# A four-layer graph network on one core: two more blocks of destinations by a dense matrix instead of gathered rows in two of its passes

## The chip, the cores and the metric

The kernel runs on one core of a Trainium2 chip. The metric is the device time of one execution in microseconds (us). Three runs of the kernel before took 3642.37, 3647.81 and 3657.47 us; the median is 3647.81 us.

## The reference

The input is a graph of 6250 nodes with 256 features each, and 106250 edges: 50000 random pairs, each in both directions, and a loop at every node, sorted by destination. Four layers follow each other, each added to its input and normalized:

```python
edge_index = jnp.stack([src, dst])
x = _layernorm(x + _L0_gnn_ref(x, edge_index, L0_gnn_weight, L0_gnn_attn_l, L0_gnn_attn_r), axis=-1)
x = _layernorm(x + _L1_gnn_ref(x, L1_gnn_W, edge_index), axis=-1)
x = _layernorm(x + _L2_gnn_ref(x, edge_index, edge_weight, L2_gnn_W1, L2_gnn_b1, L2_gnn_W2, L2_gnn_b2), axis=-1)
x = _layernorm(x + _L3_gnn_ref(x, L3_gnn_W, edge_index), axis=-1)
```

The second of them, L1, multiplies by a 256x256 matrix and sums, for each destination, the rows of its sources, scaled by the degrees. The third, L2, does this twice, with the edge weights, a bias and a ReLU each time:

```python
def gcn_layer(x, row, col, w, W, b, n):
    x = x @ W
    deg = jax.ops.segment_sum(w, col, num_segments=n)
    dinv = jnp.where(deg > 0, jax.lax.rsqrt(deg), jnp.zeros((), x.dtype))
    norm = dinv[row] * w * dinv[col]
    out = jax.ops.segment_sum(norm[:, None] * x[row], col, num_segments=n)
    return out + b
```

The fourth, L3, sums along the edges the other way round. All is float32.

## The kernel before

The 6250 nodes are 49 blocks of 128 rows, the last one shorter. After the first layer, which needs two gathers for each block only, there are four passes over the edges. Pass 1 is L1, passes 2 and 3 are the two halves of L2, and the last pass is L3. Before each pass a table of rows (`T` in HBM, also kept in SBUF as `H` or `H4`) is computed from the result of the one before: a block that is complete is turned (L2364, L2365: two transposes), multiplied by the weights (L2391, L2392), scaled and stored.

A block of destinations is summed in one of two ways.

A **gathered** block has 18 chunks of 128 edges (`NC`). For a chunk GpSimd issues one indirect DMA (L2785) that brings 128 rows of the table into one of seven slots `Gs`. In passes 2 and 3 ScalarE then scales the rows by the edge weights into the upper part `R` (L2179, `weighted_rows`), VectorE makes the one-hot `Mr` of the destinations (L1694) and the rest of the rows that the rounding of `R` lost (L1701), and TensorE adds both parts with one matmul of 512 columns (L2656). In pass 1 it is a float32 matmul of 257 columns (L2654).

A **dense** block in passes 2 and 3 is summed from a matrix of weights between its 128 destinations and all 6250 sources: 49 float32 matmuls of 256 columns (L2606, called units), whose stationary side `aw` SyncE loads from the matrix `AW` in HBM, seven units in one load of 448 KB (L2810), four loads deep. The other side are the rows `H` in SBUF. A unit is two records in the trace.

`ND` says how many blocks are dense in each pass: the last 22 of the 49. `NB0` and `NBW`, the number of gathered ones, are 27, so passes 2 and 3 have 27 x 18 = 486 chunks and 22 x 49 = 1078 units each. On TensorE the units are spread evenly between the chunks (`dense_of`): some (`LEAD`) before the first chunk, then mostly two between two chunks. `AHEAD` of pass 3 says how many of its units may run before the first chunk of pass 3, while its table is on its way out to HBM and back.

The matrix `AW` is built during pass 1, beside its 774 chunks, together with the counts `AT` that the last pass uses. For each of the 49 blocks, in the order `BORDER`, its edges are sorted by the half of a source block that they come from (L2497 to L2513) and expanded by one-hots into counts (L2527). For a block from `NBW` on, they are also expanded with the weights, in three bfloat16 parts: VectorE weights the one-hots of two parts (L1886), ScalarE those of the third (L2234), TensorE adds six matmuls for each of the 26 positions (L2556, `weigh`), ScalarE copies 13 pieces to `awp` (L2265) and SyncE stores them. `PACE` gives each block its share of the 774 chunks: a weighted block counts 17.9, a plain one 11.5, one of the six of `D1` 14.4. `D1` are blocks that pass 1 itself sums from counts (L2584); the change leaves them.

The work of the passes is written out by hand: `follow_pass`, `build_steps` and `behind` give each step the chunk behind which it is issued, on VectorE, ScalarE and TensorE apart, and each engine runs its list in order. `KEYS_AT` and `hots_behind` only place buffers on top of others in SBUF: the integers of the last pass lie over rows of the blocks from `KEYS_AT` on, and blocks between `KEYS_AT` and `NB0` wait in pass 3's table for a flag (`bad4`) that says those integers have been read.

Of the kernel before, what the change touches and what calls it, by code (L numbers as in the profile page):

```python
# [15 lines left out]
P = 128  # L16
# [7 lines left out]
NK = NBK * NC  # L24
NPR = 25
NPOS = NPR + 1
ND = {2: 22, 3: 22}
NB0 = {p: NBK - n for p, n in ND.items()}
DN0 = {2: 0, 3: ND[2] * 7, 4: (ND[2] + ND[3]) * 7}
NDW = max(ND.values())  # L30
NBW = NBK - NDW
# [6 lines left out]
NM1, HOT_AHEAD = 7, 4  # L38
CB, NB = 2, 4
NBT = (NPOS + CB - 1) // CB  # L40
AHEAD, LEAD, SLACK = {2: 6, 3: 26}, {2: 42, 3: 49}, {2: 10, 3: 24}
TAIL = 2
EPS = 1e-5
NG, NM, NX = 7, 4, 4
# [20 lines left out]
NG4, NM4, NR4 = 7, 3, 3  # L65
SELF = NCOL + NOWN
CAST_PARTS = [(0, 3), (3, 5), (5, 7)]
KEYS_AT = 11
NAW, NR = 4, 3
RINGS, HOTS = {2: 5, 3: 7}, {2: 8, 3: 10}  # L70
ROWS_BEFORE, HOTS_BEFORE, SUMS_LATER = {2: 3, 3: 4}, {1: HOT_AHEAD, 2: 2, 3: 3}, {2: 3, 3: 4}
# [198 lines left out]
def chunks_of(p):  # L270

    return (len(GB1) if p == 1 else NB0[p]) * NC


def dense_of(p, k):

    return min(ND[p] * NBK, LEAD[p] + k * (ND[p] * NBK - LEAD[p]) // (chunks_of(p) - SLACK[p]))

# [256 lines left out]
def head_steps():  # L535
# [3 lines left out]
    end = chunks_of(3)  # L539
    k0 = min(k for k in range(end) if dense_of(3, k) >= ND[3] * NBK) + 2  # L540
    there = {b: d + 1 for d, (kind, b) in FOLLOW[3][1] if kind == "table"}
# [304 lines left out]
def program(nc, a, out):  # L846
# [6 lines left out]
    with ExitStack() as ctx:  # L853
# [8 lines left out]
        def tiles(stack):  # L862
            return lambda n, s, d=F32: stack.enter_context(nc.sbuf_tensor(n, s, d))
# [3 lines left out]
        sb = tiles(whole)  # L867
# [17 lines left out]
        sb = tiles(last)  # L885
# [8 lines left out]
        sb = tiles(passes)  # L894
        H = sb("H", [P, NBK, D])
        rows4 = ExitStack()
        sb = tiles(rows4)
# [4 lines left out]
        sb = tiles(early)  # L902
# [23 lines left out]
        sb = tiles(late)  # L926
        first_rows_ = sb("first_rows_", [P, KEYS_AT, D])
        keyS = sb("keyS", [P, EC], I32)
# [3 lines left out]
        sb = tiles(passes)  # L932
# [49 lines left out]
        def hots_behind(name, dtype):  # L982

            edges = ExitStack()
            t_ = tiles(edges)(name, [P, NBK, NC], dtype)
            edges.close()
            sb(f"{name}_kept", [P, NBW, NC], dtype)
            Mr.extend([sb(f"Mr{len(Mr) + i}", [P, P], F32R) for i in range(3)])
            sb(f"{name}_rest", [P, 16])
            return t_  # L990

        idx = hots_behind("idx", U32)
        dlo = sb("dlo", [P, NBK, NC])
        wD = hots_behind("wD", F32)
        iot, ident, ones = sb("iot", [P, P]), sb("ident", [P, P]), sb("ones", [P, P])
        pid = sb("pid", [P, 1])
# [22 lines left out]
        sb = tiles(fourth)  # L1019
        key4, idx4 = sb("key4", [P, NMP, 2, SELF + 1]), sb("idx4", [P, NMP, 2, NCOL + NOWN], U32)  # L1020
        degrees_ = ExitStack()
        sb = tiles(degrees_)
# [7 lines left out]
        sb = tiles(fourth)  # L1030
# [4 lines left out]
        sb = tiles(passes)  # L1035
# [154 lines left out]
        def built(w):  # L1190

            for i in range(4):
                w.wait_ge(s_ap[i], 16 * len(range(i, NBK * (NKEPT - 1), 4)))
            for i in range(2):
                w.wait_ge(s_af[i], 16 * len(range(i, NBK, 2)))
            for i in range(3):
                w.wait_ge(s_wp[i], 16 * len(range(i, NDW * NSG, 3)))
            w.wait_ge(s_pc, len(PAIR_COUNT))
            w.wait_ge(s_wg, len(WEIGH_COUNT))
            w.wait_ge(s_cc, len(COUNT_COUNT))  # L1200
            w.wait_ge(s_cf, NC1 * len(D1))
            w.wait_ge(s_u1, NC1 * len(D1))
            w.wait_ge(s_v, at["bad"])
# [837 lines left out]
        def scalar(e):  # L2041
# [25 lines left out]
            def table(p, b):  # L2067
# [15 lines left out]
                elif p == 3:  # L2083
                    built(w)
                    w.wait_ge(s_v, at["bad4"] if KEYS_AT <= b < NB0[2] or b >= NBK - 6 else 0)
                    rows_, d_ = H4[:, b, :], d2
# [266 lines left out]
        def tensor(e):  # L2353
# [235 lines left out]
            def unit(p, u):  # L2589
# [5 lines left out]
                if s_ == 0:  # L2595
                    if d >= 2:
                        w.wait_ge(s_v, at["bias", b - 2] if p == 3 else at["sum", 2, b - 2])
                    elif p == 3:
                        w.wait_ge(s_v, at["sum", 2, NBK - 2 + (d - ND[2]) % 2])
                    else:  # L2600
# [404 lines left out]
```

## Time and profile before

| | |
|---|---|
| median of three runs | 3647.81 us |
| the profiled execution | 3647.33 us, its span 3645.4 us |
| mean granted clock of TensorE | 0.947 |
| TensorE matmuls busy | 3187.3 us (87%) |
| VectorE, ScalarE, GpSimd busy | 65%, 48%, 63% |
| chain that ended last | TensorE 72%, VectorE 9%, issue 7%, ScalarE 4% |
| DMA | 688.50 MB, 188 GB/s from and to HBM |

Busy time is the time in which an engine has at least one instruction running; a matmul's end is modelled, so matmuls that follow each other overlap. The chain of waits goes back from the last instruction to what released each one, and so splits the span over the work that could not have been shorter without the end coming sooner. In a group of instructions the number behind x is how many there are, then their busy time and the mean of one, then the idle time of the engine just before them and what ended most of it. The passes are told apart by the first and last start of their chunks: L2654 runs from 252.5 to 1526.8 us, L2656 from 1554.8 to 3077.8 us.

### The profile page before, as it was taken

The page shows a single profiled execution, that of the slowest core. Times are in us where ns is not written, and L with a number is a line of the kernel's source. Part 1 is how long each engine was busy: PE and PEld are TensorE (multiplying, and loading weights), DVE is VectorE, ACT ScalarE, POOL GpSimd, SP SyncE. Part 2 cuts the span into 40 slices and gives each one's busy share as a digit, 9 for nine tenths or more (in the row PEclk, how much of TensorE's full clock was granted, in tenths as well). Part 3 has the DMA queues.
Part 4 walks back from the last instruction along what each step waited for, and adds up shares of the span by engine and source line. Part 5 has one row for each costly group of instructions (what it writes and reads, how often), then busy time and mean ns, then how long its engine had stood idle before and what let it go on. Part 6 is the DMA issues. An engine that isn't in the chain of part 4 may idle for free.

```text
span 3645.4 us, 58440 instructions
## 1 busy us (share of the span) xinstructions
PE 3187.3 (87%) x18853; PEld 2566.0 (70%) x18853; DVE 2374.8 (65%) x8623; ACT 1749.0 (48%) x4661; POOL 2286.3 (63%) x2215
## 2 busy tenths in 40 slices
PE   5787988888979888788999898999988999989997
PEld 5666777676757666576777777777777776777776
DVE  5766777777767777466666665455555556566666
ACT  3556666666656666433333333333333334444443
POOL 5536666666666666566666666566666664566664
PEclk8988989999999999999999999999999999999999
DMA  5346666666656667765656565556666666656564
GB/s 178 99 146 185 206 193 191 208 189 193 210 173 204 205 188 226 243 186 173 185 179 191 179 189 176 180 187 195 192 185 191 197 191 210 229 191 196 189 198 131
DMA packets 328177, 688.50 MB, mean 189 GB/s; under 512 B 64022, under 2 KB 168924, under 8 KB 326970
## 3 DMA queue, kind: packets, MB, share of 16 engines
q1 hardware_dynamic: 215102, 392.17, 32.2%
q0 software_dynamic: 103952, 284.41, 27.2%
q10 hardware_dynamic: 8812, 8.11, 0.7%
q8 instruction: 154, 2.52, 0.3%
q14 instruction: 157, 1.29, 0.1%
HBM read 506.51 MB, written 177.95 MB: 188 GB/s over the span
## 4 chain that ended last, share of the span: by engine, by line
PE 72%; DVE 9%; issue 7%; ACT 4%; another core or an unknown queue 3%; DMA 3%; POOL 1%; SPq 0%; ACTq 0%; DVEq 0%
PE PS L2606 25%; PE PS L2711 8%; PE PS L2654 7%; PE PS L2656 6%; PE PS L2556 4%; PE PS L2584 3%; PE PS L2527 3%; PE PS L2391 3%; PE PS L2696 2%; PE PS L2392 2%; DMA Gs<-T,idx 1%; PE PS L2513 1%; DVE soh L1882 1%; PE PS L2364 1%
## 5 line engine op out<-in xcount | busy, mean ns | idle before, releaser
L2785 POOL DMA_INDIRECT Gs<-T,idx x1746 | 1837.0, 1052 | 991.4 <-issue 339.7
L2606 PE MATMUL PS<-H,aw 128*128 128x256 f32 x4312 | 1150.3, 392 | 64.1 <-issue 56.2
L2606 PEld LDWEIGHTS PS<-H,aw 128*128 128x128 f32 x4312 | 829.0, 196 | 214.3 <-issue 92.1
L2179 ACT ACTIVATE R<-Gs,wD 128x256 fp32r<-128x256 f32 x972 | 466.6, 504 | 910.5 <-PE PS L2656 460.7
L1701 DVE SCALAR_TENSOR_TENSOR R<-Gs,wD,R 128x256 fp32r<-128x256 f32 x972 | 467.0, 480 | 618.0 <-ACT R L2179 315.7
L2656 PE MATMUL PS<-R,Mr 128*128 128x512 f32 x972 | 573.6, 592 | 24.1 <-issue 10.5
L2654 PE MATMUL PS<-Gs,M 128*128 128x257 f32 x1548 | 510.0, 414 | 13.8 <-DMA Gs<-T,idx 7.5
L2799 POOL DMA_INDIRECT G<-T,idx x312 | 323.8, 1038 | 223.8 <-DVE Mr L2014 75.1
L2711 PE MATMUL PS<-HH,cr 128*128 128x512 f32 x1617 | 439.4, 399 | 3.4 <-DVE cr L1971 3.0
L2711 PEld LDWEIGHTS PS<-HH,cr 128*128 128x128 f32 x1617 | 311.0, 193 | 73.5 <-DVE cr L1971 4.3
L2556 PEld LDWEIGHTS PS<-wdoh,soh 128*128 128x128 bf16 x3432 | 242.3, 100 | 136.9 <-issue 33.8
L2556 PE MATMUL PS<-wdoh,soh 128*128 128x128 bf16 x3432 | 285.8, 226 | 51.6 <-issue 14.3
L2246 ACT CAST atp<-PS 128x512 bf16<-128x512 f32 (+1 forms) x441 | 247.9, 567 | 164.0 <-PE PS L2527 96.8
L2654 PEld LDWEIGHTS PS<-Gs,M 128*128 128x128 f32 x1548 | 272.8, 202 | 40.1 <-DMA Gs<-T,idx 10.8
L2527 PE MATMUL PS<-soh,doh 128*128 128x256 bf16 x931 | 221.8, 284 | 88.9 <-issue 44.4
L1694 DVE TENSOR_SCALAR Mr<-iot,dlo 128x128 fp32r<-128x128 f32 x972 | 284.8, 294 | 0.0
L1690 DVE TENSOR_SCALAR M<-iot,dlo 128x128 f32<-128x128 f32 x774 | 221.7, 288 | 69.1 <-PE PS L2654 59.7
L2328 ACT CAST R<-G 128x256 fp32r<-128x256 f32 x312 | 124.0, 404 | 258.8 <-PE PS L2696 185.9
L1882 DVE TENSOR_TENSOR soh<-iob,clf 128x512 bf16<-128x512 bf16 (+1 forms) x595 | 242.4, 407 | 0.1
L2656 PEld LDWEIGHTS PS<-R,Mr 128*128 128x128 f32 x972 | 190.7, 196 | 65.1 <-issue 21.9
L1881 DVE TENSOR_TENSOR doh<-irepD,clb 128x256 bf16<-128x256 bf16 (+1 forms) x595 | 170.2, 286 | 87.8 <-PE PS L2542 37.4
L2265 ACT COPY awp<-PS 128x512 f32<-128x512 f32 (+1 forms) x286 | 162.7, 569 | 130.4 <-PE PS L2556 88.1
(337 smaller groups left out, 4762.7 us busy)
## 6 DMA issues: line engine op xcount, KB each, us to landing
aw<-AW SPq DMA_DIRECT2D x308, 448.0 KB
AW<-awp SPq DMA_DIRECT2D x264, 256.0 KB
AT<-atp SPq DMA_DIRECT2D x392, 128.0 KB
br<-AT SPq DMA_DIRECT2D x56, 896.0 KB
Gs<-T,idx POOLq DMA_INDIRECT x1746
AT<-atf SPq DMA_DIRECT2D x49, 256.0 KB
T<-H SPq DMA_DIRECT2D x96, 128.0 KB
cr<-AT SPq DMA_DIRECT2D x7, 1024.0 KB
```

Source lines behind the costliest of these rows:

```text
L1694: ins = e.tensor_scalar(Mr[hot][:, :], iot[:, :], dlo[:, b, c:c + 1], None, ALU.is_equal)
L1701: done(e.scalar_tensor_tensor(out=both[:, D:2 * D], in0=G[slot][:, 0:D], scalar=wD[:, b, c:c + 1], in1=both[:, 0:D].bitcast(F32), op0=ALU. ...
L1882: done(e.tensor_tensor(twos(soh[n_ % NB][:, 0:g, :]), twos(iob[:, :].unsqueeze(1).to_broadcast([P, g, D])), clf[j][:, j0:j0 + g, :].unsque ...
L2179: e.activation(R[at_][:, 0:D], G[slot][:, 0:D], ACT.Copy, scale=wD[:, k // NC, k % NC:k % NC + 1]).then_inc(s_rw, 1)
L2527: ins = e.matmul(ps, d_, s_, start=j != own + 1, stop=True)
L2556: ins = e.matmul(ps[:, h * P:(h + 1) * P], soh[n_ % NB][:, q, h * P:(h + 1) * P], wdoh[n_ % NB][:, t, :, q], start=j != own + 1 and h == 0 ...
L2606: ins = e.matmul(ps, aw[n_ % NAW][:, s_ % 7, :], rows_in(p)[:, s_, :], start=s_ == 0, stop=s_ == NBK - 1)
L2654: e.matmul(ps, M[m % NM1][:, :], G[slot][:, 0:D + 1], start=c == 0, stop=c == NC - 1).then_inc(s_mm, 1)
L2656: e.matmul(ps, Mr[HOTS_AT[m][0]][:, :], R[ROWS_AT[m][0]][:, :], start=c == 0, stop=c == NC - 1).then_inc(s_mm, 1)
L2711: ins = e.matmul(bank4(s)[:, :], cr[(j + 1) % 2][:, bb, (s % 4) * P:(s % 4 + 1) * P], HH[:, :, b, :], start=b == 0, stop=b == NBK - 1)
L2785: e.indirect_dma_start(G[slot][:, 0:D], None, TAB[p][0:N, :], bass.IndirectOffsetOnAxis(ap=idx[:, block_of(p, k), k % NC:k % NC + 1], axis ...
L2799: e.indirect_dma_start(G4[:, n_ % NG4, :], None, TAB[4][0:N, :], bass.IndirectOffsetOnAxis(ap=idx4[:, s_ // 2, s_ % 2, c:c + 1], axis=0)). ...
```

## The change

Two blocks, 25 and 26, are dense in passes 2 and 3 instead of gathered: `ND` is 24, and `NB0`, `NBW`, `DN0`, `NDW`, `BORDER`, `PACE` and the loops over them follow from it. The other three edits keep the buffers apart: `AHEAD` of pass 3 from 26 to 24 units, `KEYS_AT` from 11 to 9, and the remainder of the space behind `idx` and `wD` from 16 to 48 numbers.

```diff
-ND = {2: 22, 3: 22}
+ND = {2: 24, 3: 24}
 NB0 = {p: NBK - n for p, n in ND.items()}
...
-AHEAD, LEAD, SLACK = {2: 6, 3: 26}, {2: 42, 3: 49}, {2: 10, 3: 24}
+AHEAD, LEAD, SLACK = {2: 6, 3: 24}, {2: 42, 3: 49}, {2: 10, 3: 24}
...
-KEYS_AT = 11
+KEYS_AT = 9
...
-            sb(f"{name}_rest", [P, 16])
+            sb(f"{name}_rest", [P, 48])
```

Over the whole program TensorE gets 392 more records of L2606 (196 units), 312 more of L2556 and 72 fewer of L2656; GpSimd 72 fewer gathers; ScalarE 72 fewer of L2179, 52 more of L2234 and 26 more of L2265; VectorE 72 fewer each of L1694 and L1701 and 26 more of L1886; SyncE 28 more loads and 26 more stores.

On TensorE in the middle of pass 3, from its 100th chunk on, there stood before (`R` are the gathered rows, `aw` the dense matrix):

```order
L2656 MATMUL PS<-R,Mr 128x512
L2606 MATMUL PS<-H,aw 128x256 x2
L2656 MATMUL PS<-R,Mr 128x512
L2606 MATMUL PS<-H,aw 128x256 x2
L2656 MATMUL PS<-R,Mr 128x512
L2391 MATMUL PS<-W,xT 128x256
L2392 MATMUL PS<-W,xT 128x256
L2606 MATMUL PS<-H,aw 128x256 x3
L2656 MATMUL PS<-R,Mr 128x512
L2606 MATMUL PS<-H,aw 128x256 x2
```

In this order x2 counts units; the trace has two records for each. From the same chunk on there now stands:

```order
L2656 MATMUL PS<-R,Mr 128x512
L2606 MATMUL PS<-H,aw 128x256 x3
L2656 MATMUL PS<-R,Mr 128x512
L2606 MATMUL PS<-H,aw 128x256 x3
L2656 MATMUL PS<-R,Mr 128x512
L2391 MATMUL PS<-W,xT 128x256
L2392 MATMUL PS<-W,xT 128x256
L2606 MATMUL PS<-H,aw 128x256 x2
L2656 MATMUL PS<-R,Mr 128x512
L2606 MATMUL PS<-H,aw 128x256 x3
```

Three units between two chunks are now as frequent as two, where two were the rule.

On TensorE where pass 2 ends and pass 3 begins, from the last chunk of pass 2 to the first of pass 3, there stood before (`hb` is the last block's result, `xT` its turned form, from which the last rows of pass 3's table come):

```order
L2656 MATMUL PS<-R,Mr 128x512
L2606 MATMUL PS<-H,aw 128x256 x6
L2364 MATMUL PS<-ident,hb 128x128
L2365 MATMUL PS<-ident,hb 128x128
L2391 MATMUL PS<-Wt,xT 128x256
L2392 MATMUL PS<-Wt,xT 128x256
L2606 MATMUL PS<-H,aw 128x256 x23
L2656 MATMUL PS<-R,Mr 128x512
```

There now stands:

```order
L2656 MATMUL PS<-R,Mr 128x512
L2606 MATMUL PS<-H,aw 128x256 x4
L2364 MATMUL PS<-ident,hb 128x128
L2365 MATMUL PS<-ident,hb 128x128
L2391 MATMUL PS<-Wt,xT 128x256
L2392 MATMUL PS<-Wt,xT 128x256
L2606 MATMUL PS<-H,aw 128x256 x25
L2656 MATMUL PS<-R,Mr 128x512
```

Two units moved from ahead of the last product to behind it.

On TensorE in pass 1, from its 149th chunk on, where block 5 of `D1` was built before (`clb` and `doh` belong to its counts):

```order
L2654 MATMUL PS<-Gs,M 128x257
L2538 MATMUL PS<-clb,doh 128x3
L2542 MATMUL PS<-doh,soh 128x128 x2
L2527 MATMUL PS<-soh,doh 128x256 x2
L2513 MATMUL PS<-OHP,S 128x130 x2
L2654 MATMUL PS<-Gs,M 128x257
```

From the same chunk on there now stands the building of a weighted block (`wdoh` are the weighted one-hots):

```order
L2654 MATMUL PS<-Gs,M 128x257
L2556 MATMUL PS<-wdoh,soh 128x128 x6
L2527 MATMUL PS<-soh,doh 128x256 x2
L2513 MATMUL PS<-OHP,S 128x130 x2
L2654 MATMUL PS<-Gs,M 128x257
```

Weighted and other blocks now alternate strictly in `BORDER`, 24 against 25, and each gets a slightly smaller share of the chunks.

## Rows read from the trace of the kernel before

**Rows 1.** Busy time by stretch: start:end, length, each engine, clock, DMA.

```profile
core 0: us, PE busy (x) PEld busy (x) DVE busy (x) ACT busy (x) POOL busy (x), PEclk, DMA share, GB/s
245.00:1530.00 1285.00, 1090.87 (x8887) 859.66 (x8887) 941.83 (x3866) 803.86 (x2462) 840.75 (x774) 0.94 0.64 199
1530.00:2300.00 770.00, 695.22 (x3718) 565.10 (x3719) 475.96 (x1630) 271.41 (x617) 506.05 (x481) 0.96 0.60 183
2300.00:3078.00 778.00, 707.23 (x3031) 583.64 (x3029) 435.85 (x1596) 304.03 (x730) 491.17 (x493) 0.95 0.60 188
```

**Rows 2.** Chain of waits, both passes, 1530 to 3078 us, by line.

```profile
by line: PE PS L2606 58.6%; PE PS L2656 14.7%; issue 7.8%; PE PS L2391 3.0%; PE PS L2392 2.7%; another core or an unknown queue 2.5%; PE PS L2577 1.6%; ACT R L2179 1.3%; DVE R L1701 1.1%; DMA Gs<-T,idx 1.1%; PE PS L2364 0.9%; PE PS L2365 0.
```

**Rows 3.** Chain in order of time, 2300 to 2350 us: start, length, what.

```profile
2325.23 10.20 PE PS L2606 x46
2335.42 0.24 PE PS L2656
...
2338.72 0.24 PE PS L2656
2338.96 0.86 PE PS L2606 x4
2339.82 0.23 PE PS L2656
2340.06 1.29 PE PS L2606 x6
```

**Rows 4.** Groups of instructions, 1530 to 3078 us.

```profile
L2606 PE MATMUL PS<-H,aw 128*128 128x256 f32 x4312 | 1150.3, 392 | 64.1 <-issue 56.2 <-DMA aw<-AW 6.0 <-ACT H L2091 0.6
L2785 POOL DMA_INDIRECT Gs<-T,idx x972 | 995.7, 1024 | 542.1 <-issue 185.4 <-DVE Mr L1694 143.6 <-DVE R L1701 74.7
...
L1701 DVE SCALAR_TENSOR_TENSOR R<-Gs,wD,R 128x256 fp32r<-128x256 f32 x972 | 467.0, 480 | 618.0 <-ACT R L2179 315.7 <-issue 299.8
L2179 ACT ACTIVATE R<-Gs,wD 128x256 fp32r<-128x256 f32 x972 | 466.6, 504 | 910.5 <-PE PS L2656 460.7 <-DMA Gs<-T,idx 192.4 <-remote 178.2
```

**Rows 5.** Instructions in order of time, 2636 to 2656 us: start, length, what.

```profile
2638.19 14.91 SPq L2810 DMA_DIRECT2D aw<-AW  x3
...
2649.47 0.95 POOL L2785 DMA_INDIRECT Gs<-T,idx  x1 [0.30 <-DVE Mr L1694]
2652.67 0.51 ACT L2179 ACTIVATE R<-Gs,wD 128x256 fp32r<-128x256 f32 x1 [5.12 <-remote]
...
2653.58 0.45 PE L2364 MATMUL PS<-ident,X 128*128 128x128 f32 x1 [6.88 <-ACT xT L2059]
```

**Rows 6.** TensorE's waits, 1530 to 3078 us: total, times, longest.

```profile
PE PS L2606 <- issue: 56.2, 88, 2.4
PE PS L2364 <- ACT xT L2059: 21.3, 6, 6.9
PE PS L2391 <- ACT H L2091: 18.8, 6, 6.2
...
PE PS L2656 <- DVE R L1701: 8.0, 8, 3.7
...
PE PS L2606 <- DMA aw<-AW: 6.0, 2, 3.1
```

**Rows 7.** Chain in order of time, 1200 to 1210 us.

```profile
1207.25 0.69 PE PS L2556 x12
```

**Rows 8.** Groups of instructions, pass 1, 260 to 1525 us, shapes apart.

```profile
L2234 ACT ACTIVATE wdoh<-doh,clw 128x128 bf16<-128x128 bf16 x572 | 210.0, 440 | 1.5 <-DVE OHP L1860 0.8 <-DVE rq L1293 0.7
...
L2265 ACT COPY awp<-PS 128x512 f32<-128x512 f32 x264 | 154.5, 585 | 117.5 <-PE PS L2556 80.6 <-remote 21.0 <-issue 8.5
L1886 DVE TENSOR_TENSOR wdoh<-doh,clb 128x512 bf16<-128x512 bf16 x286 | 119.0, 416 | 0.0
```

**Rows 9.** Sums over seven stretches of weighted, then of plain blocks, pass 1.

```profile
sum 241.00, PE 201.34 PEld 160.63 DVE 186.75 ACT 168.19 POOL 155.68; mean PE 28.76 PEld 22.95 DVE 26.68 ACT 24.03 POOL 22.24
...
sum 116.40, PE 104.23 PEld 80.75 DVE 77.89 ACT 60.75 POOL 82.51; mean PE 14.89 PEld 11.54 DVE 11.13 ACT 8.68 POOL 11.79
```

## The prediction

> **What bounds the kernel now.** I read the stretches first [rows 1]: graph pass 1 runs from 245 to 1530 us, pass 2 to 2300, pass 3 to 3078, the last pass to the end. In passes 2 and 3 TensorE is busy for 695 of 770 and 707 of 778 us, VectorE, ScalarE and GpSimd for 35 to 66%. A busy TensorE need not be the bound, since the ends of its matmuls are modelled; so I read the chain of waits next. Over the 1548 us of both passes, 58.6% of the chain are the matmuls of the dense blocks (L2606) and 14.7% those of the gathered ones (L2656) [rows 2]. In order of time [rows 3] the two simply alternate: 0.23 us for a gathered chunk, 0.86 us for the four records of two dense units, 1.29 us for six, nothing between them. Where 46 records stand together they take 10.20 us, which is 0.44 us for a unit of two records.
>
> From the shares: 58.6% of 1548 us is 907 us, over 2156 units 0.421 us each. 14.7% is 228 us, over 972 chunks 0.234 us each. A gathered block (18 chunks) thus costs TensorE 4.2 us, a dense block (49 units) 20.6 us. What a chunk costs the others is larger, a gather 1.02 us on GpSimd, 0.50 on ScalarE, 0.48 on VectorE [rows 4], but these lie beside TensorE.
>
> TensorE does wait at times. GpSimd issues its gathers one behind the other with 0.30 us between two of 0.95, so 1.25 us apart at best [rows 5]. In the same rows three loads of the dense matrix (SyncE, 14.91 us) are on their way when ScalarE stands 5.12 us for a gather to land, and a transpose of TensorE 6.88 us behind it. TensorE's own list of waits is short, though [rows 6]: 56.2 us of "issue" before dense matmuls, 21.3 and 18.8 us before the transposes and products that follow a block, 8.0 us for rows, 6.0 us for a load of the dense matrix.
>
> **The change part by part.** *Units and chunks.* Two blocks in each of two passes change sides: 4 x 49 = 196 units come and 4 x 18 = 72 chunks go. Units: 196 x 0.421 = +82.5 us. Chunks: 72 x 0.234 = -16.9 us. Both stand on the chain, so their sum, +65.6 us, is the core of the forecast. Turns and products that follow a block stay 49 in each pass. The work taken from VectorE (72 x 0.48 for rows and as many one-hots), ScalarE (72 x 0.50) and GpSimd (72 x 1.02) lay under TensorE and gives nothing by itself.
>
> *Issue.* 7.8% of the chain, 121 us, is "issue". Of it 56.2 us stand before dense matmuls [rows 6], 0.026 us a unit. 196 units bring +5 us; the ends are 0 and the same share of all 121 us (196 of 2156), +11.
>
> *Waits for gathered rows.* "Another core or an unknown queue", ScalarE's and VectorE's steps on the rows and the gathers themselves are 2.5 + 1.3 + 1.1 + 1.1 = 6.0% of the chain [rows 2], 93 us. This can only shrink, by 7% with the number of chunks (-7 us) at the least and by all of it (-93) at the most. A reason for more than 7%: between two follow-ups TensorE now needs 0.234 + 2.22 x 0.421 = 1.17 us for a chunk with its units (1078 units for 486 chunks), less than the 1.25 us in which GpSimd issues one; with 2.61 units for each of 450 chunks it needs 1.33 us, and the gathers keep up. A reason against all of it: the long stall of [rows 5] is a landing that takes long beside matrix loads, and of these there are 28 more. I take a third, -30 us.
>
> *Building the matrix in pass 1.* Two more blocks are expanded with weights. That is 2 x 26 x 6 = 312 small matmuls (L2556); twelve in a row take 0.69 us on the chain [rows 7], so 312 x 0.0575 = +17.9 us on TensorE. Beside them stand 52 ScalarE steps of 0.440 and 26 copies of about 0.585 us (38 us), and 26 VectorE steps of 0.416 (11 us) [rows 8]. By the chunks that `PACE` gives a block, seven stretches in which a weighted one is built take 241.0 us, 34.4 each; seven of plain blocks 116.4, 16.6 each [rows 9]. The difference, 17.8 us, is an upper end of 36 us for two blocks, but the weighted stretches hold some 19 chunks against 12 and the 774 chunks of the pass stay as they are. Seven chunks at 1.25 us apart are 8.8 us, which leaves 9.0 a block, 18 for both. In a weighted stretch VectorE is at 77%, TensorE 84%, ScalarE 70%, so no engine hides it all. I take +22 us, with ends of 10 (TensorE's part half hidden) and 36.
>
> *Loads, stores, small edits.* 28 more loads of 448 KB and 26 more stores against 72 gathers of 128 KB fewer: near even in bytes, at a DMA share of 0.60 [rows 1], and a load held TensorE for 6.0 us in all: nothing, with +3 us as the bad end. Between passes 2 and 3 the units run early fall from 26 to 24, but 25 instead of 23 then stand behind the last product; the chain shows that 23 (10.20 us) already cover the table's way out and back, as a chunk follows at once [rows 3]. Nothing, at worst the 0.86 us of two units. Blocks 9 and 10 now wait for the flag `bad4` too, but by the program's order they are summed some 80 chunks after it is set: nothing.
>
> Sum: 82.5 - 16.9 + 5 - 30 + 22 = +62.6 us. The profiled execution took 3647.33 us (its span is 3645.4), half a microsecond under the median of 3647.81, so the forecast is 3710 us for either. The ends add up to 82.5 - 16.9 - 93 + 10 = -17 and 82.5 - 16.9 + 11 - 7 + 36 + 4 = +110.
>
> One rule speaks against this reading. In the two passes the weight loads are busy for 565.10 + 583.64 = 1148.7 of 1548 us, 74% [rows 1]. The Trainium skill (Perfetto Trace Analysis, "Identifying the Most-Contended Engine") says that a busy share of matmuls is a poor measure of how near TensorE is to its limit and that one should look at its weight loads' busy share instead; by it a quarter of the passes would be free and the added units would fit into it. The trace disagrees in the stretches of [rows 3], where loads lie under matmuls that follow each other without a gap; by its rule the outcome is the third rival below.
>
> **The rivals.** *The waits for rows go almost whole.* For it: the 1.17 against 1.25 us above. Against: only 8.0 us of TensorE's waits are for rows directly [rows 6]. Then 82.5 - 16.9 + 5 - 85 + 18 = +4 us: 3651, no change. Chance 0.10.
>
> *The new work costs its full price.* The waits only fall by 7 us, since loads and gathers still collide, and pass 1 pays 36 us as VectorE and ScalarE have little room in a weighted stretch: 82.5 - 16.9 + 11 - 7 + 36 = +106, 3753. For it: [rows 9]; against: the chunks that move between stretches. Chance 0.18.
>
> *The gathers set the pace.* If the time of a chunk, 1548 / 972 = 1.59 us, were that of the path from GpSimd through ScalarE and VectorE, and the units filled holes, 72 chunks fewer would save 114.7 us, with pass 1 -93: 3555, faster. It decides as soon as TensorE stands before most chunks with its units done. For it: GpSimd, with 996 us of gathers [rows 4] and 0.30 us behind each, is taken for over 80% of the time. Against: the gapless alternation [rows 3], and ScalarE waits 460.7 us for TensorE to free a place for rows [rows 4], so rows are ahead of TensorE. Chance 0.06.
>
> **How the numbers follow.** The forecast has 0.66, its own range being 3685 to 3745 (the waits between -7 and -50, pass 1 between 14 and 30). 3710 is the predicted time. For 8 in 10 the range takes in most of the dear rival and some of the way to the second: 3674 to 3755. About 0.5%, 18 us, is what a measurement can tell from no change. Slower by more holds the forecast, the dear case and a little of the first rival: 0.88. Within: 0.07. Faster: 0.05.
>
> **What would show it.** Passes 2 and 3 together should take some 1590 us, with 4704 records of L2606 at 0.42 us for two on the chain and 900 chunks at 0.23; the chain's waits for rows should fall from 93 to about 60 us; pass 1 should end near 1552 instead of 1530. The forecast is wrong if the alternation of L2656 and L2606 shows shorter pieces than before, if the two passes together stay below 1550 us, or if pass 1 grows by over 40 us. That the units are not added would show in the count of L2606.

## The result, and the profile after

The changed kernel took 3571.86 us (median of 10 runs, 3563.19 to 3586.70), beside 3646.94 us (10 runs) for the kernel before on the same chip. The ratio is 0.9794, with an interval of 0.9773 to 0.9815: 75 us faster. The prediction was 3710 us, slower, with a range of 3674 to 3755; it was wrong in sign.

| | before | after |
|---|---|---|
| span of the profiled execution | 3645.4 us | 3561.7 us |
| last chunk of pass 1 starts at | 1526.8 us | 1529.7 us |
| from there to the last chunk of pass 3 | 1551.0 us | 1466.6 us |
| rest | 567.6 us | 565.4 us |

All of the gain lies in passes 2 and 3. The busy time by stretch of the changed kernel, the same columns as [rows 1]:

```profile
core 0: us, PE busy (x) PEld busy (x) DVE busy (x) ACT busy (x) POOL busy (x), PEclk, DMA share, GB/s
245.00:1530.00 1285.00, 1096.33 (x9193) 870.41 (x9193) 953.20 (x3891) 827.84 (x2540) 839.18 (x773) 0.95 0.65 200
1530.00:2265.00 735.00, 699.97 (x3874) 585.50 (x3874) 455.35 (x1568) 256.42 (x583) 467.64 (x445) 0.99 0.65 201
2265.00:2997.00 732.00, 705.69 (x3202) 599.28 (x3200) 413.26 (x1523) 288.43 (x696) 453.51 (x457) 0.99 0.64 203
```

TensorE did 196 units more and was busy for 1405.7 us in both passes, 1402.5 before: its busy time did not grow although its work did. GpSimd was busy for 921 us, 997 before. TensorE's granted clock rose from 0.96 and 0.95 to 0.99. The DMA moved bytes at 201 and 203 GB/s instead of 183 and 188.

The chain of waits over both passes, 1530 to 2997 us, by line, beside [rows 2]:

```profile
by line: PE PS L2606 69.2%; PE PS L2656 14.8%; PE PS L2391 3.2%; PE PS L2392 2.9%; issue 2.5%; PE PS L2577 1.6%; PE PS L2364 0.9%; DMA aw<-AW 0.8%; PE PS L2365 0.7%; another core or an unknown queue 0.5%; DMA Gs<-T,idx 0.5%; DMA T<-tst 0.4%
```

L2606 now has 69.2% of 1467 us, 1015 us, against 907: 108 us more for 196 units. But "issue" fell from 121 to 37 us, "another core or an unknown queue" from 39 to 7, the gathers' landing from 17 to 7, and ScalarE's and VectorE's steps on the rows are below the last item shown.

The groups of instructions in the same stretch (count, busy time, mean ns, idle time before them and what ended it), beside [rows 4]:

```profile
L2606 PE MATMUL PS<-H,aw 128*128 128x256 f32 x4704 | 1181.0, 383 | 23.8 <-issue 12.8 <-DMA aw<-AW 9.2 <-ACT H L2091 0.6
L2785 POOL DMA_INDIRECT Gs<-T,idx x900 | 919.6, 1022 | 537.7 <-issue 179.1 <-DVE Mr L1694 123.9 <-DVE R L1701 78.6
...
L2179 ACT ACTIVATE R<-Gs,wD 128x256 fp32r<-128x256 f32 x900 | 435.0, 504 | 868.7 <-PE PS L2656 559.1 <-issue 129.8 <-DMA Gs<-T,idx 119.2
```

TensorE stood 23.8 us before units, 64.1 before. ScalarE waits longer for TensorE to free a place for rows, 559.1 us against 460.7, and shorter for rows to land, 119.2 against 192.4: rows are further ahead of their use. GpSimd's line hardly changed but for its count: 1022 ns each, and about as long idle, 537.7 us for 900 gathers after 542.1 for 972.

**What that line says of the bound.** In no profile here do two gathers of GpSimd stand less than 0.30 us apart [rows 5], and that time is not counted as busy. So before the change GpSimd was taken for 995.7 + 972 x 0.30 = 1287 of 1548 us, 83%, and stood for the other 250 us, 17% (19.2 and 17.4 of them for the two tables). After, it stood for 537.7 - 900 x 0.30 = 268 us. My reading after the result: GpSimd's issue set the time over 83% of the passes, TensorE over the other 17%. By this reading a gather costs (1.024 + 0.30) x 0.83 = 1.10 us and a unit only 0.421 x 0.17 = 0.07 us. These two prices were not on record before the first runs: what was expected of `more_units` and `fewer_gathers` is a good deal wider, and the shares stand on record first with `only_pass2`. The rival is the prediction's: TensorE's own work sets the time and the gain is from elsewhere. The experiments were made to tell these apart; where a time is given for both passes, it is counted as in the table, in one profiled execution each.

### The profile page after: what moved, and what is told of

The parts are those of the page before. It is cut to its first block, busy times and chain, and to the rows that moved or that the text cites. A ratio compares the mean times of both kernels' runs of the same rounds, so it can differ in the third digit from the quotient of the medians.

```text
span 3561.7 us, 59560 instructions
## 1 busy us (share of the span) xinstructions
PE 3199.9 (90%) x19485; PEld 2609.1 (73%) x19485; DVE 2343.4 (66%) x8515; ACT 1742.0 (49%) x4671; POOL 2211.5 (62%) x2143
## 3 DMA queue, kind: packets, MB, share of 16 engines
q14 instruction: 157, 1.29, 0.1%
## 4 chain that ended last, share of the span: by engine, by line
PE 77%; DVE 10%; issue 4%; ACT 3%; another core or an unknown queue 2%; DMA 2%; POOL 0%; SPq 0%; ACTq 0%; DVEq 0%
PE PS L2606 29%; PE PS L2711 9%; PE PS L2654 7%; PE PS L2656 6%; PE PS L2556 5%; PE PS L2584 3%; PE PS L2527 3%; PE PS L2696 3%; PE PS L2391 2%; PE PS L2392 2%; DVE soh L1882 1%; DVE M L1690 1%; PE PS L2513 1%; PE PS L2364 1%
## 5 line engine op out<-in xcount | busy, mean ns | idle before, releaser
L2785 POOL DMA_INDIRECT Gs<-T,idx x1674 | 1760.4, 1052 | 989.0 <-issue 328.6
L2606 PE MATMUL PS<-H,aw 128*128 128x256 f32 x4704 | 1181.0, 383 | 23.8 <-issue 12.8
L2606 PEld LDWEIGHTS PS<-H,aw 128*128 128x128 f32 x4704 | 884.9, 191 | 160.1 <-issue 34.4
L2179 ACT ACTIVATE R<-Gs,wD 128x256 fp32r<-128x256 f32 x900 | 435.0, 504 | 868.7 <-PE PS L2656 559.1
L1701 DVE SCALAR_TENSOR_TENSOR R<-Gs,wD,R 128x256 fp32r<-128x256 f32 x900 | 433.5, 482 | 571.1 <-ACT R L2179 293.8
L2656 PE MATMUL PS<-R,Mr 128*128 128x512 f32 x900 | 520.8, 581 | 7.5 <-issue 5.0
L2556 PEld LDWEIGHTS PS<-wdoh,soh 128*128 128x128 bf16 x3744 | 260.2, 100 | 166.2 <-issue 38.4
L2556 PE MATMUL PS<-wdoh,soh 128*128 128x128 bf16 x3744 | 307.8, 225 | 72.0 <-ACT wdoh L2234 24.4
L2654 PEld LDWEIGHTS PS<-Gs,M 128*128 128x128 f32 x1548 | 268.2, 198 | 32.3 <-issue 7.2
L1694 DVE TENSOR_SCALAR Mr<-iot,dlo 128x128 fp32r<-128x128 f32 x900 | 263.3, 294 | 0.1
L2265 ACT COPY awp<-PS 128x512 f32<-128x512 f32 (+1 forms) x312 | 176.6, 570 | 134.3 <-PE PS L2556 86.2
L2234 ACT ACTIVATE wdoh<-doh,clw 128x128 bf16<-128x128 bf16 x624 | 228.7, 440 | 0.0
```

The lines of the kernel that those rows point to most:

```text
L1694: ins = e.tensor_scalar(Mr[hot][:, :], iot[:, :], dlo[:, b, c:c + 1], None, ALU.is_equal)
L1701: done(e.scalar_tensor_tensor(out=both[:, D:2 * D], in0=G[slot][:, 0:D], scalar=wD[:, b, c:c + 1], in1=both[:, 0:D].bitcast(F32), op0=ALU. ...
L2179: e.activation(R[at_][:, 0:D], G[slot][:, 0:D], ACT.Copy, scale=wD[:, k // NC, k % NC:k % NC + 1]).then_inc(s_rw, 1)
L2556: ins = e.matmul(ps[:, h * P:(h + 1) * P], soh[n_ % NB][:, q, h * P:(h + 1) * P], wdoh[n_ % NB][:, t, :, q], start=j != own + 1 and h == 0 ...
L2606: ins = e.matmul(ps, aw[n_ % NAW][:, s_ % 7, :], rows_in(p)[:, s_, :], start=s_ == 0, stop=s_ == NBK - 1)
L2654: e.matmul(ps, M[m % NM1][:, :], G[slot][:, 0:D + 1], start=c == 0, stop=c == NC - 1).then_inc(s_mm, 1)
```

## Experiments: which engine sets the pace

**More units, as many gathers** (`more_units`). TensorE repeats 99 units in each pass of the kernel before.

```diff
-                ins = e.matmul(ps, aw[n_ % NAW][:, s_ % 7, :], rows_in(p)[:, s_, :], start=s_ == 0, stop=s_ == NBK - 1)
+                for _ in range(1 + (s_ % (9 + 2 * (d % 2)) == 5)):
+                    ins = e.matmul(ps, aw[n_ % NAW][:, s_ % 7, :], rows_in(p)[:, s_, :], start=s_ == 0, stop=s_ == NBK - 1)
```

> The kernel before, in which TensorE computes 99 of the 1078 dense units of each of passes 2 and 3 twice (198 in all, so those blocks' sums are wrong); gathers, loads and all other engines' work stay. Theory (the gathers set the pace: TensorE's waits are a reserve that longer units between chunks eat up): the two passes grow by 0 to 35 us, not by 198 x 0.421 = 83 us. Rival (TensorE's own work bounds the passes, and the change gains elsewhere): +70 to +95 us.

Measured: ratio 1.0037 (1.0014 to 1.0059), 13.5 us more for 198 units, 0.07 us each (0.03 to 0.11 by the interval); the passes took 1564.7 us, 14 more. The groups of this kernel from 1534 to 3099 us (its L2607 is L2606, its L2786 the gathers):

```profile
L2607 PE MATMUL PS<-H,aw 128*128 128x256 f32 x4708 | 1217.0, 387 | 32.3 <-issue 25.2 <-DMA aw<-AW 5.3 <-ACT H L2091 0.6
L2786 POOL DMA_INDIRECT Gs<-T,idx x972 | 1001.9, 1031 | 552.7 <-issue 186.4 <-DVE Mr L1694 145.3 <-DVE R L1701 93.7
```

The count rose by 396 records and TensorE's idle time before them fell from 64.1 to 32.3 us. GpSimd stood 552.7 - 972 x 0.30 = 261 us, 250 before. The units went into time in which TensorE had been waiting or running slowly. The prediction's price, 83 us, is refuted.

**Fewer gathers, as many units** (`fewer_gathers`). The other way round: 37 gathers of each pass are left out, every 13th, and nothing else (the counts that say which gather has landed follow).

```diff
+                    if pass_gather(p, k) in LEFT_OUT:
+                        continue
                     e.indirect_dma_start(G[slot][:, 0:D], None, TAB[p][0:N, :],
```

> The kernel before, in which GpSimd leaves out the gather of every 13th chunk of passes 2 and 3 (37 in each, 74 in all; those chunks use rows already in their slot, so their sums are wrong); ScalarE, VectorE and TensorE do all their work as before. Theory (the gathers set the pace): 74 x 1.25 us = 92 us at most, so -55 to -95 us in the two passes. Rival (the gain of the change comes from work taken off VectorE, ScalarE or TensorE, or from TensorE's order alone): between -15 and +5 us.

Measured: ratio 0.9777 (0.9732 to 0.9821), 81 us less, 1.10 us for each gather (0.88 to 1.32 by the interval; the medians lie 75 us apart, 1.01 each); the passes took 1476.4 us, 75 less. That it meets the reading's 1.10 to the last digit is luck. ScalarE, VectorE and TensorE had as much to do as before. The gathers are work that the prediction held for hidden. The chain of this kernel over both passes, 1536 to 3013 us:

```profile
by line: PE PS L2607 53.1%; PE PS L2657 13.6%; issue 5.5%; another core or an unknown queue 4.7%; DMA Gs<-T,idx 3.4%; PE PS L2392 3.1%; PE PS L2393 2.7%; DVE R L1702 2.5%; ACT R L2180 1.9%; PE PS L2578 1.6%; DVE Mr L1695 1.3%; PE PS L2365 0
```

This is the line that corrects the method. The same 4312 records of the units have 53.1% of 1477 us here, 784 us, and 907 us in [rows 2]. A share of this chain is therefore not a price: 123 us of units went from it when only gathers were taken away.

**Both at once.** The two edits above in one kernel.

> Both edits of the two kernels run with it: 198 units computed twice and 74 gathers left out, the kernel before otherwise. Theory (gathers set the pace): the waits go and the added units then cost most of their price, so about as the changed kernel plus its 72 chunks on TensorE (17 us), less pass 1: -80 to -40 us against before. Rival (TensorE bounds, gathers free): +60 to +85 us.

Measured: ratio 0.9818 (0.9774 to 0.9861), 66.5 us less; the passes took 1490.5 us, 61 less. The two effects add: -81 and +13.5 make -68. Even with 74 gathers fewer, 198 units cost 14 us in the profiles. What this kernel lacks of the changed one is the building in pass 1, the 28 loads more, and that the chunks leave ScalarE, VectorE and TensorE.

**The change in one pass alone.** `ND` is 24 in one pass and 22 in the other (`only_pass2`, `only_pass3`); 24 matrices are built for either, and `AHEAD` and `KEYS_AT` are those of the changed kernel.

```diff
-ND = {2: 22, 3: 22}
+ND = {2: 24, 3: 22}
```

> 24 dense blocks in pass 2, 22 in pass 3 (24 matrices are built in pass 1 for either). Theory (over some 84% of the passes, where no gather waits for a slot, GpSimd sets the time, over the other 16% TensorE): 36 x 1.33 x 0.84 = -40 us and +98 x 0.421 x 0.16 = +7 us, so pass 2 about -33 us (between -20 and -50), pass 3 within 10 us of before, pass 1 +3 to +15. Rival (the gain is in the seam between the passes or in one pass's order of steps): the pass that is changed alone gains nothing, or all 80 us.

> 22 dense blocks in pass 2, 24 in pass 3. By the same theory pass 3 about -33 us (-20 to -50), pass 2 within 10 us of before; the rival as for the change in pass 2 alone.

Measured: 0.9918 (0.9886 to 0.9949) and 0.9892 (0.9839 to 0.9945), 30 and 39 us less, building included (26 and 24 by the medians). Both ran on a chip on which the kernel before took 3592.77 us, and of which there is no profile of the kernel before, so their passes are compared with each other. By stretch, first the kernel with 24 in pass 2:

```profile
1504.00:2264.00 760.00, 735.30 (x4045) 616.73 (x4044) 467.73 (x1608) 269.43 (x608) 481.37 (x458) 0.99 0.67 203
2264.00:3001.00 737.00, 663.31 (x2873) 550.18 (x2871) 423.25 (x1554) 294.65 (x706) 476.58 (x480) 0.95 0.61 189
```

and the one with 24 in pass 3:

```profile
1516.00:2328.00 812.00, 735.59 (x3885) 596.62 (x3884) 489.83 (x1682) 282.15 (x643) 523.13 (x493) 0.96 0.62 187
2328.00:3012.00 684.00, 665.44 (x3030) 566.36 (x3029) 398.94 (x1481) 277.35 (x671) 442.05 (x444) 0.99 0.66 207
```

Pass 2 takes 760 us instead of 812, pass 3 684 instead of 737: some 52 us each, past the upper end of 50 that was expected, and well past the 33 that the two shares gave. So the shares name the engine, and their prices fall short here. Each change alone saves time, and the two savings together about make that of the whole change; so the gain isn't in the seam between the passes or in one of them. The clock goes with it: 0.99 in the changed pass, 0.95 or 0.96 in the other.

## Experiments: what about the gathers costs the time

**Narrow rows, narrow loads** (`narrow_rows`, `narrow_loads`). A gather's price could be the landing of its 128 KB, or the loads of the matrix could delay that landing, as [rows 5] suggested. The bytes of either are cut in the kernel before, not their number.

```diff
-                    e.indirect_dma_start(G[slot][:, 0:D], None, TAB[p][0:N, :],
+                    few = D if p == 1 or k < NG else 32
+                    e.indirect_dma_start(G[slot][:, 0:few], None, TAB[p][0:N, :].rearrange("n (a d) -> (n a) d", d=few),
```

```diff
-                dma(aw[i % NAW][:, :, :].rearrange("p s d -> p (s d)"),
-                    AW[NB0[p] - NBW + n_ // 7, :, (n_ % 7) * 7 * P:(n_ % 7 + 1) * 7 * P], s_la[i % NAW])
+                wide = 7 * P if i < NAW else P
+                dma(aw[i % NAW][:, :, :].rearrange("p s d -> p (s d)")[:, 0:wide],
+                    AW[NB0[p] - NBW + n_ // 7, :, (n_ % 7) * 7 * P:(n_ % 7) * 7 * P + wide], s_la[i % NAW])
```

> The kernel before, in which every gather of passes 2 and 3 (but the first seven of each) brings 32 numbers for each of its 128 rows instead of 256: as many gathers and as many rows, an eighth of the bytes (sums are wrong). Theory (what sets the pace is GpSimd's issue, 1.25 us from one gather to the next): the two passes change by -25 to +5 us. Rival (what sets it is how long the rows take to land): -50 us or more.

> The kernel before, in which the loads of the dense matrix (but the first four) bring one of their seven units: as many loads, a seventh of their bytes (sums are wrong). Theory (GpSimd's issue sets the pace): -30 to +5 us in the two passes. Rival (matrix loads beside the gathers delay the rows' landing, and that is the lost time): -50 to -100 us.

Measured: 0.9995 (0.9966 to 1.0024) and 0.9992 (0.9964 to 1.0020): no change. Both passes by stretch, of narrow rows and of narrow loads:

```profile
1533.00:3087.00 1554.00, 1395.54 (x6748) 1148.52 (x6748) 911.87 (x3235) 575.41 (x1348) 988.75 (x973) 0.95 0.41 115
```

```profile
1525.00:3076.00 1551.00, 1404.07 (x6747) 1148.44 (x6747) 910.55 (x3236) 576.49 (x1349) 1000.37 (x973) 0.95 0.37 109
```

The last two columns show that the traffic did fall, from 0.60 and 186 GB/s to 0.41 and 115, and to 0.37 and 109. The time and GpSimd's busy 988.75 and 1000.37 us stayed. So it is not the bytes, of the rows or of the loads, that a gather's price comes from. That it comes from the issue is what is left, and it fits the pauses below.

**A slot less.** In the changed kernel one of the seven slots is put out of use.

```diff
-                w.wait_ge(s_v, at["low", m])
+                w.wait_ge(s_v, at["low", m + 1])
```

> The changed kernel, in which a gather of passes 2 and 3 waits until the chunk six places ahead of it has left its slot, not seven: one slot of the ring is out of use. If the slots are what lets GpSimd run ahead while the others do what follows a block: +20 to +90 us in the two passes, with GpSimd's time behind closed slots (242 us for 138 gathers) up by as much. If only the number of gathers counts and slots are plenty: within 8 us.

Measured: 0.9790 (0.9752 to 0.9828) of before, 3571.97 us, about the changed kernel's ratio (0.9794); the passes took 1458.2 us. The gathers from 1538 to 2996 us:

```profile
L2785 POOL DMA_INDIRECT Gs<-T,idx x900 | 918.0, 1020 | 527.6 <-issue 171.0 <-DVE Mr L1694 134.7 <-DVE R L1701 72.6
```

GpSimd stands for 527.6 - 900 x 0.30 = 258 us, no longer than with seven. My idea that the change works by a thicker cushion of rows in the slots falls: six slots do as well as seven.

**GpSimd held up.** In the kernel before, GpSimd pauses ahead of every 8th gather.

```diff
+                    if p > 1 and k % 8 == 7:
+                        landed, count = gather_of(pass_gather(p, k - 1))
+                        w.wait_ge(s_g[landed], count)
```

> The kernel before, in which GpSimd ahead of every 8th gather of passes 2 and 3 waits until the gather before it has landed (some 1 to 2 us, 120 times). It asks about the stretches in which TensorE issues its records 0.5 to 1.6 us apart with no wait in the trace (149 such gaps, 45 clusters, in the kernel before; they begin when GpSimd has issued a median of 13 gathers without a stop). If long unbroken rows of gathers cause them: under 60 gaps. If they come where rows run short: 149 or more, as rows come later still. In time, gathers setting the pace: +60 to +160 us in the passes, less up to 80 us if the gaps go.

Measured: 1.027 (1.0222 to 1.0318), 97 us more. GpSimd's waits from 1500 to 3139 us:

```profile
POOL Gs L2788 <- DMA Gs<-T,idx: 89.9, 24, 5.2
```

Summed from its gaps between gathers, GpSimd stood some 111 us longer than in the first profile of before, which is from another chip (364 against 253 us, each gap less 0.30), and most of that arrived at the end. On the other question, TensorE's slow stretches, see the last section.

## Experiments: where TensorE takes over, and the price of building

**26 dense blocks.** The two more use a matrix that is there, so pass 1 is that of the changed kernel. `AHEAD` of pass 3 and `KEYS_AT` go on as in the change, to 22 and 7.

```diff
-ND = {2: 24, 3: 24}
+ND = {2: 26, 3: 26}
...
-NDW = max(ND.values())
+NDW = 24
...
-                    AW[NB0[p] - NBW + n_ // 7, :, (n_ % 7) * 7 * P:(n_ % 7 + 1) * 7 * P], s_la[i % NAW])
+                    AW[max(0, NB0[p] - NBW + n_ // 7), :, (n_ % 7) * 7 * P:(n_ % 7 + 1) * 7 * P], s_la[i % NAW])
```

> The changed kernel with 26 dense and 23 gathered blocks in passes 2 and 3; pass 1 still builds 24 matrices, and the two blocks more read one that is there already (their sums are wrong). Against the changed kernel, gathers setting the pace throughout: 72 x 1.25 = -90 us. By the two limits together: TensorE's own steps, 1355 us after, would come to some 1421 of the 1466 us, so only -45 to 0 us are left. By the prediction's prices (units on the path): +55 to +66 us.

Measured: 0.9807 (0.9770 to 0.9844) of before, about as the changed kernel (0.9794); the passes took 1477.9 us, 11 more. That lies just above the -45 to 0 that two limits were to give: TensorE is at its limit, and its limit is a little higher than I had worked out. The groups from 1532 to 3010 us:

```profile
L2606 PE MATMUL PS<-H,aw 128*128 128x256 f32 x5096 | 1247.1, 382 | 11.2 <-DMA aw<-AW 7.5 <-issue 2.9 <-ACT H L2091 0.6
...
L2785 POOL DMA_INDIRECT Gs<-T,idx x828 | 798.0, 964 | 669.9 <-DVE Mr L1694 266.2 <-DVE R L1701 110.3 <-DVE big L1711 91.5
```

Here GpSimd stands for 669.9 - 828 x 0.30 = 422 us, where the kernels above without a pause stand for 240 to 282, and TensorE's waits for "issue" before units are down to 2.9 us. And the stretch of both passes of this kernel:

```profile
1532.00:3010.00 1478.00, 1456.58 (x7390) 1243.02 (x7390) 841.13 (x2927) 529.34 (x1192) 799.47 (x829) 0.99 0.66 202
```

TensorE is busy for 1456.58 of 1478 us. This is what a bound by TensorE looks like in this kernel; [rows 1], with 1402 of 1548, was not it.

**25 dense blocks, built and used.**

```diff
-ND = {2: 22, 3: 22}
+ND = {2: 25, 3: 25}
...
-    dense = {(2 * d + 1) * NBK // (2 * NDW): NBW + d for d in range(NDW)}
+    dense = {i: NBW + d for d, i in enumerate(sorted([*range(1, NBK, 2), 44]))}
```

The other three edits follow the change's (23 units ahead, keys at 8, a remainder of 66).

> 25 dense blocks in passes 2 and 3, 24 gathered, all 25 matrices built in pass 1 (weighted blocks at every odd place of its order and at place 44). By the two limits: GpSimd's time falls by 36 x 1.33 us = 48, of which some 40 count; TensorE's limit is that of 26 dense blocks (1478 us for both passes, measured) less one block in each, 33 us: 1445. So passes 2 and 3 at about 1445 us, 21 less than the changed kernel (between 0 and -35), pass 1 +3 to +12: against the changed kernel -30 to +10 us. By gathers alone: -40 us in the passes. By the prediction's prices: +28 us.

Measured: 0.9781 (0.9736 to 0.9827) on the chip of 3592.77 us. The passes took 1445.6 us, where the two limits gave 1445; as the limit of TensorE was measured on a slower chip (3651.35 us for the kernel before), so close a hit is luck. Its distance to the changed kernel needed one chip for both; on another chip it ran again, beside the kernels before and after:

> 25 dense and 24 gathered blocks, as before on another chip. Two limits: -20 us in passes 2 and 3 against the changed kernel, +3 to +12 us in pass 1, so 0.990 to 0.999 of the changed kernel. If 24 were already where TensorE takes over: 1.000 to 1.010.

> The kernel before unchanged, for a profile on the same chip as the three runs beside it (chips differ: the kernel before took 3592.77 us on the one of the last four runs and 3647 to 3654 us on the others). Ratio 1.000 within 0.003.

> The changed kernel unchanged: 0.975 to 0.985 of before; passes 2 and 3 together 65 to 90 us shorter than in the profile of before taken beside it, with under half of its gaps of 0.5 to 1.6 us between TensorE's records (149 and 41 in the first two profiles).

Measured: before 0.9996 (0.9982 to 1.0011), after 0.9775 (0.9749 to 0.9801), 25 blocks 0.9740 (0.9715 to 0.9765). The passes took 1557.2, 1464.5 and 1451.2 us. So the change repeats, 93 us in the passes, and the 25th block gives them another 13. Of these, pass 1 (8 us later) and the last pass (7 us longer) take back more in the profile; in the medians it is 3566.33 against 3574.73 us. The two intervals overlap, so 25 is not shown to be faster than 24. Its gathers, 1538 to 2989 us:

```profile
L2785 POOL DMA_INDIRECT Gs<-T,idx x864 | 852.0, 986 | 581.2 <-DVE Mr L1694 169.4 <-issue 141.6 <-DVE R L1701 92.5
```

GpSimd already stands for 581.2 - 864 x 0.30 = 322 us: TensorE takes over somewhere between 24 and 26 blocks.

**Building 24 matrices, using 22.** The buffers follow, as two blocks are gathered whose matrix is built.

```diff
-NDW = max(ND.values())
+NDW = 24
```

> The kernel before, in which the matrix of 24 blocks is built in pass 1, but passes 2 and 3 use 22 of them: the price of building two more by itself. By the trace after, in which the last chunk of pass 1 starts 3 us later: 0 to +8 us. By the prediction's term: +22 us, between +10 and +36.

> 24 matrices built in pass 1, 22 used, timed more closely than the first time (+13.5 us, 5 to 22): by that measurement +8 to +18 us against before, by the first profile of the changed kernel (last chunk of pass 1 3 us later) 0 to +8, by the prediction +22.

Measured: 1.0037 (1.0014 to 1.0061), then 1.0018 (0.9998 to 1.0039): 13.5 and 6.6 us. The last chunk of pass 1 starts 6 us later than in the profile of before taken beside the second. Some of the price lies behind pass 1: GpSimd's wait for the first table, from 1538 to 1610 us in the second of these kernels,

```profile
POOL Gs L2785 <- DMA T<-tst: 30.3, 1, 30.3
```

is 28.4 us in the changed kernel, and 19.2 and 21.0 in the two profiles of the one before. The last matrices seem to go out ahead of that table; no run shows that by itself.

## Why the prediction was wrong

*Units and chunks, +65.6 us.* The counts were right, and so is a unit's price while TensorE sets the time: with 26 blocks the chain gives 0.43 us each. The step that failed is to put this price on the path: "Both stand on the chain". I took the chain's shares for it, 83 us for 196 units, and `more_units` shows 0.07 us each, 14 for 198. The prediction's own sign of being wrong came in: the passes, forecast at some 1590 us, took 1467, below its 1550.

*"The work taken from VectorE, ScalarE and GpSimd lay under TensorE and gives nothing by itself."* This is the sentence that turned the sign. The price of 0 for a gather is the term that failed most: 74 gathers alone are worth 81 us. The number was at hand: 1.02 us busy [rows 4] and 0.30 between two [rows 5] make 83% of the passes, beside a TensorE of 91% whose busy time was stretched.

*Issue, +5 us, and waits for gathered rows, -30 us.* Both were taken as parts of the chain that scale with counts. Issue before units fell from 56.2 to 12.8 us, and the waits from 93 us to 26 at most (two items of 0.5%, and two that stand below the last one shown, 0.4%). The prediction named the right reason, 1.17 us for a chunk on TensorE against 1.25 on GpSimd, and then let it change the waits by a third only. By the runs it decides which engine sets the time.

*Building, +22 us.* Too large: 6.6 and 13.5 us measured, one below its range of 10 to 36 and one inside. Which engine took the 312 small matmuls in without loss, no run shows.

*Loads, small edits, 0.* `narrow_loads` agrees: a seventh of the bytes changes nothing. The edits were not run by themselves.

*The arguments against the fast rival.* The gapless alternation of [rows 3] is one stretch of less than 50 us, and even its own view ends otherwise; its last lines, not shown there, are

```profile
2344.42 0.23 issue
2344.66 0.38 PE PS L2606
2345.03 1.05 issue
2346.08 0.47 PE PS L2656
2346.55 2.36 issue
```

That is 3.6 us of "issue" in 4.5. The short list of waits in [rows 6] leaves out that TensorE also ran slowly (last section). ScalarE's 460.7 us behind TensorE [rows 4] grew in the faster kernel. So none of them showed TensorE to be the bound. The rival had the mechanism, "the gathers set the pace", but priced a chunk at all the time there is for one, 1.59 us, GpSimd's standing included; the reading above has 1.32 us, of which 83% count, 1.10. Its 3555 us comes nearest of the four to the measured 3572, in part by luck, as its gathers are 72 x 0.49 = 35 us too dear by these prices. Its chance was put at 0.06.

The rule that the prediction weighed and set aside, in the Trainium skill (Perfetto Trace Analysis, "Identifying the Most-Contended Engine"), judges TensorE's room by the busy share of its weight loads, beside the part of its peak rate that it reaches. The loads were busy for 74% of the passes before, and 1243.02 of 1478 us, 84%, where TensorE did set the time, so the runs agree that there was room, and put it at about an eighth (74 against 84%) rather than a quarter. The same section of the Trainium skill takes busy time as a fair measure for GpSimd; by it GpSimd was at 64%, with the 0.30 us between gathers it was at 83%, and leaving gathers out shows that it set the pace.

*What the prices now give.* 196 x 0.07 - 72 x 1.10 + 7 to 14 us of building is -58 to -52; measured are -75 us. The rest may be the work that a chunk no longer makes on ScalarE, VectorE and TensorE, or lie within the intervals (81 us for the gathers is 65 to 98); no run took that work away by itself, and it stays open.

## What to carry to other kernels

Add up each engine's occupied time with the gap that always stands between two instructions of its own. Here two engines came to 83 and 91% of a stretch, and the chain of waits gave its largest share to the one that came last, not to the one whose work was worth taking away. The cheapest test is to repeat some of one engine's work and leave out some of the other's: here it gave 0.07 us for a unit that had 0.42 us of the chain, and 1.10 us for a gather, where the landings of all 972 had 1.1% of the chain. Move work from the one to the other until the first stands clearly longer (here between 24 and 26 blocks), and no further.

## What was unexpected

**A stretch in which all engines are slow.** In the two profiles of the kernel before there are 149 and 134 places in both passes where a record of a unit or chunk starts 0.5 us or more after the one ahead of it, with no wait in the trace; in the changed kernel there are 40 and 39, with 26 blocks 14. One of those that are left, in the chain of the changed kernel in order of time (start, length, what):

```profile
2308.94 1.29 PE PS L2606 x6
2310.23 0.23 PE PS L2656
2310.46 0.65 PE PS L2606 x3
2311.11 1.37 issue
2312.48 0.38 PE PS L2606
2312.86 1.05 issue
2313.91 0.58 PE PS L2656
2314.49 1.55 issue
2316.03 0.59 PE PS L2606
2316.62 0.13 issue
2316.75 2.29 PE PS L2606 x5
```

and what GpSimd, ScalarE and VectorE do meanwhile (start, length, instruction, idle time before it):

```profile
2313.00 0.95 POOL L2785 DMA_INDIRECT Gs<-T,idx  x1 [0.31 <-issue]
...
2314.68 0.51 ACT L2179 ACTIVATE R<-Gs,wD 128x256 fp32r<-128x256 f32 x1 [7.18 <-PE PS L2656]
2315.22 0.48 DVE L1701 SCALAR_TENSOR_TENSOR R<-Gs,wD,R 128x256 fp32r<-128x256 f32 x1 [6.62 <-issue]
...
2315.98 0.94 POOL L2785 DMA_INDIRECT Gs<-T,idx  x1 [2.03 <-issue]
```

TensorE waits for nothing that the trace shows, ScalarE and VectorE stand for about 7 us, and GpSimd goes on issuing until it stands too. In the kernel before such stretches begin when GpSimd has issued a median of 12 to 13 gathers without a stop, where 6 is the median over all. With GpSimd's pauses there were 64 such places, just over the 60 that was expected if long rows of gathers cause them, while the unchanged passes of the two kernels with one pass changed, on the same chip, have 62 and 63. That speaks against rows that come late as their cause, since the pauses made rows later; that long unbroken rows of gathers cause them fits, but one profile does not settle it.

These places raise a rival that the sums above do not name. Beyond the 0.22 us of a usual record they take 108 and 88 us before and 28 and 24 after, nearly the size of the gain; so the gain could be that they go, and not that GpSimd has less to issue. The pauses speak against it: they took about half of these places away, and the time did not fall by it, but rose by 97 us, most of the 111 that GpSimd stood longer. How gathers that set the pace show on TensorE as such places, and hardly as waits for rows (8.0 us in the first profile, 19.7 in the second), stays open.

**The clock follows the feed.** Behind that stretch, in which TensorE did little for 5 us, five records take 2.29 us, 0.46 each; they take 0.215 in the first line (1.29 for six). The granted clock is 0.50 in these 2.29 us and 1.00 in the 1.29: the lower of its two levels, 1.2 GHz, against 2.4. A granted clock of 0.95 to 0.96 over 1548 us means, as an estimate from these rows, some 140 us at the lower level, 0.99 some 30. So a part of what TensorE "did" before was the same work at half speed, which goes far to explain how its busy time could stay at 1402 to 1406 us with 196 units more. `fewer_gathers` and `more_units` both stand at 0.97, from whichever side TensorE was fed better:

```profile
1534.00:3099.00 1565.00, 1462.73 (x7145) 1209.46 (x7143) 912.51 (x3236) 577.18 (x1348) 1003.38 (x973) 0.97 0.60 184
```

```profile
1536.00:3013.00 1477.00, 1363.16 (x6750) 1133.77 (x6748) 912.49 (x3236) 576.49 (x1348) 935.47 (x899) 0.97 0.62 188
```

The first is `more_units`. The second, `fewer_gathers`, has TensorE's work of before and 39 us less of its busy time. The clock alone is not the gain: by the same estimate 0.97 instead of 0.955 gives back some 26 us of TensorE's work in `fewer_gathers`, and its passes are 75 us shorter.
